# Identity products that nobody reads, in the waits of TensorE of a gated attention and feed-forward block

## The chip, the cores and the metric

The kernel runs on one core of one Trainium2 chip. The metric is the time of one execution on the device, in microseconds, and lower is better. A core has TensorE (PE, with its weight loads shown as PEld), VectorE (DVE), ScalarE (ACT), GpSimd (POOL) and SyncE (SP, which issues the transfers here). Each engine takes its own instructions in order, and waits on semaphores for the others.

## The reference

Two batches of 1024 rows of 256 numbers go through cross-attention with 8 heads over a context of 154 rows, and then through a feed-forward block with quantised products and a convolution of three taps. Cut to what matters:

```python
def attention(q, k, v, attention_weight, gamma, beta):
    scores = jnp.einsum('bhqd,bhkd->bhqk', qh, kh)
    probs = jax.nn.softmax(scores, axis=-1)
    rank = jnp.argsort(jnp.argsort(-attention_weight, axis=-1), axis=-1)
    probs = probs * (rank < 32)                 # the 32 largest of each row of 154 are kept
    probs = probs / (jnp.sum(probs, axis=-1, keepdims=True) + 1e-5)
    out = jnp.einsum('bhqk,bhkd->bhqd', probs, vh)
    return layernorm(out) * gamma + beta

def ffn(x, w1, conv_w, conv_b, w2):
    h = bit_linear(x, w1)                       # rows to 8 bits, weights to -1, 0, 1
    h = silu(depthwise_conv1d(h, conv_w, conv_b))
    return bit_linear(h, w2)

x = x + tanh(g_xattn) * attention(layernorm(x), ctx, ctx, fside, gamma, beta)
x = x + tanh(g_ffn) * ffn(layernorm(x), w1, conv_w, conv_b, w2)
```

## The kernel before

The 2048 rows are 16 tiles of 128 (NT = 16, LAST = 15). The code of each engine is a list of its own: a function `one(i)` is called for i from 0 (or a little below) to 15, with pieces of several tiles in it, and a hand-written tail follows. The order of the work on an engine is that of its code; the engines meet at semaphores alone.

VectorE looks for the 32 largest of 8 x 154 weights of each row: four rounds of eight MAX8 (L1255) and eight MATCH_REPLACE8 (L1261) in each tile. At the head of its `one(i)` stands `attention_out(i - 2)` (L1276 to L1284), which reads the product of tile i - 2 from PSUM (`ps_o`) and so waits for TensorE's `attend`. In the middle stands `largest_in(i - 2)` (L1320), which waits for ScalarE's `normalise_x` (`xn`, L1059).

TensorE's `one(i)` runs, in this order: the second half of the convolution of tile i - 4 (`convolve`, L746 and L749: plain float32 products of 128 columns), turns of `zi` (L773), the first half of the convolution, the scores of tile i for four heads (L675), the turn of tile i - 1's exponentials for four heads (`exT_turn`, L692 and L693, into `ps_b`), the second product of tile i - 5 (`second_product`, L785), the turn for the other four heads, the turn of `xi` (L798), a product that spreads the row scales (`scale_row`, L807), the first product (L818), the attention products (`attend`, L708 and L712, into `ps_o`), the turn of the next queries (L722) and the scores of the other four heads. A turn is written `pe.transpose`, with the identity `ident` as one operand; `pe.matmul` is a plain product.

Before the second turn TensorE waits for ScalarE's copy of the first (`exT`, L973), since both go through `ps_b`; before the turn of `xi` for ScalarE (`xi`, L1013); before `scale_row` for GpSimd (`dqdiag`, L523). The first tiles have more waits, since ScalarE and GpSimd prepare weights and constants there: the context's keys are turned at the start (L644, after the transfer of `ctx_rem`) and, for the second batch, at i = 3, where ScalarE then copies them (`copy_keys`, L910, the last step sets `kT_copied` to 16) ahead of its own work on the row.

PSUM is full. Of `ps_o` (512 columns) the attention's result takes columns 0 to 263, the second product 0 to 255, and the second batch's keys columns 0 to 153 and 256 to 409 for a short time.

Of the kernel before, what the change touches and what calls it, by code (L numbers as in the profile page):

```python
# [20 lines left out]
P = 128  # L21
# [12 lines left out]
def gated_block(nc, x, ctx_in, fside, g_xattn, g_ffn, gamma, beta, w1, conv_w, conv_b, w2, out):  # L34
    B, S, D = x.shape
    _, H, _, S2 = fside.shape
# [6 lines left out]
    G = 2  # L43
    HG = H // G
# [9 lines left out]
    with ExitStack() as stack:  # L54
        def sb(name, shape, dt=F32):
            return stack.enter_context(nc.sbuf_tensor(name, shape, dt))

        def pb(name, shape, dt=F32):
            return stack.enter_context(nc.psum_tensor(name, shape, dt))

        def sem(name):
            return stack.enter_context(nc.semaphore(name))
# [98 lines left out]
        ident = sb("ident", [P, P])  # L161
# [11 lines left out]
        ps_a = pb("ps_a", [P, 2, 512])  # L173
        ps_b = pb("ps_b", [P, 2, 512])
        ps_o = pb("ps_o", [P, 512])
# [4 lines left out]
        def exT_ps(t, g):  # L180
            pair = ps_s if t == NT - 1 and g == 0 else ps_b
            return pair[:, :, :].rearrange("p b n -> p (b n)")[:, 0:(HG + 1) * P].rearrange("p (h n) -> p h n", n=P)
# [13 lines left out]
        def dqr_ps(t):  # L196
            return ps_s[:, 1, 0:P] if t == LAST else ps_m[:, 0:P]

        def kT_ps(b, g):
            return ps_m[:, 0:S2] if b == 0 and g == 0 else ps_o[:, 256 * (b * g):256 * (b * g) + S2]  # L200

        LAST = NT - 1
# [15 lines left out]
        ident_step = sem("ident_step")  # L218
# [5 lines left out]
        kT_copied = sem("kT_copied")  # L224
# [39 lines left out]
        o_used = sem("o_used")  # L264
# [32 lines left out]
        th_done = sem("th_done")  # L297
# [15 lines left out]
        ADDED = NT - 5  # L313
# [3 lines left out]
        def live(t):  # L317
            return 0 <= t < NT
# [4 lines left out]
        def since(eng, s, n):  # L323
            if n > 0:
                eng.wait_ge(s, n)
# [310 lines left out]
        @block.tensor  # L636
        def _(pe):

            pe.wait_ge(ctx_loaded, 32)
            pe.wait_ge(ident_step, 3)  # L640

            def turn_keys(b, g):
                keys = kT_ps(b, g)
                pe.transpose(keys[:, 0:P], ctx_main[:, b, g * P:g * P + P], ident[:])  # L644
                pe.transpose(keys[:, P:S2], ctx_rem[:, b, g * P:g * P + P], ident[0:REM, 0:REM]).then_inc(kT_done, 1)

            for g in range(G):
                turn_keys(0, g)
            pe.wait_ge(kT_copied, HG)

            def weights_sum(k):
                pe.wait_ge(wabs_done, k + 1)
                pe.matmul(ps_a[:, k, 0:1], ones[:], wabs[:, k:k + 1], start=True, stop=True).then_inc(wsum_done, 1)
# [25 lines left out]
            def exT_turn(t, g):  # L679
                v = t % 2  # L680
                pe.wait_ge(rem_done, 2 * t + g + 1)
                pe.wait_ge(keep_done, 2 * t + g + 1)
                if g == 0 and t < LAST:
                    since(pe, h_copied, t - 1)
                elif g == 0:
                    pe.wait_ge(exp_done, H * NT)
                elif t < LAST:
                    pe.wait_ge(exT_copied, 2 * t + 1)
                else:
                    pe.wait_ge(h_copied, t - 1)  # L690
                for j in range(HG):
                    pe.transpose(exT_ps(t, g)[:, j], ex[:, v, HG * g + j, 0:P], ident[:])  # L692
                pe.transpose(exT_ps(t, g)[:, HG], ex_rem[:, v, HG * g:HG * g + HG].rearrange("p h k -> p (h k)"),  # L693
                             ident[:]).then_inc(exT_done, 1)
# [81 lines left out]
            def second_product(s):  # L776
                pe.wait_ge(ziT_copied, s + 1)

                pe.wait_ge(o_used, min(s + 4, NT) if s < ADDED else NT)
                if s > ADDED:  # L780
                    pe.wait_ge(res_done, s)
                else:
                    since(pe, h2_scaled, s)
                for c in range(HC):
                    mm = pe.matmul(h2_ps, ziT[:, c], w2T[:, c], start=(c == 0), stop=(c == HC - 1))  # L785
                mm.then_inc(h2_done, 1)

            def turn_xi(t):

                pe.wait_ge(xi_done, t + 1)  # L790
                if t < 3:
                    pe.wait_ge(qT_copied, t + 3)
                elif t < LAST - 1:
                    pe.wait_ge(ziT_copied, t - 2)
                else:
                    pe.wait_ge(dqr_copied, t)
                for g in range(DC):
                    tr = pe.transpose(m16[:, g * P:g * P + P], xi[:, g * P:g * P + P], ident_h[:])  # L798
                tr.then_inc(xiT_done, 1)

            def scale_row(t):
                pe.wait_ge(dqd_done, t + 1)
                if t == LAST:
                    pe.wait_ge(exT_copied, 2 * NT)
                else:
                    pe.wait_ge(xiT_copied, t + 1)
                pe.matmul(dqr_ps(t), ones[:], dqdiag[:], start=True, stop=True).then_inc(dqr_done, 1)  # L807

            def first_product(t):
# [9 lines left out]
                                       start=(d == 0), stop=(d == DC - 1))  # L819
                mm.then_inc(h_done, 1)  # L820

            def one(i):
                t, r, s, y, f = i - 1, i - 2, i - 5, i - 4, i + 1
                if live(y):
                    convolve(y, 1)
                if live(s):
                    turn_zi(s)
                if live(y):
                    convolve(y, 0)
                if live(i):  # L830
                    scores(i, 0)
                if i == 3:
                    pe.wait_ge(o_used, 2)
                    for g in range(G):
                        turn_keys(1, g)
                if live(t):
                    exT_turn(t, 0)
                if live(s):
                    second_product(s)
                if live(t):  # L840
                    exT_turn(t, 1)
                if i == LAST:
                    scores(LAST, 1)
                    attend(t, 1)
                    attend(t, 0)
                if live(r):
                    turn_xi(r)
                    scale_row(r)
                    first_product(r)
                if live(t) and i < LAST:  # L850
                    attend(t, 1)
                    attend(t, 0)
                if i == 0:
                    weights_sum(0)
                if live(f):
                    turn_q(f)
                if i == 0:
                    weights_sum(1)
                if live(i) and i < LAST:
                    scores(i, 1)  # L860
                if i in (1, 2):
                    weights_turn(i - 1)

            for i in range(-1, NT):
                one(i)
# [617 lines left out]
```

## Time and profile before

| | |
|---|---|
| median of 3 runs | 388.6 us (388.39 to 389.92) |
| the profiled execution, its own time | 390.02 us |
| its span, from the first to the last instruction | 388.2 us |
| mean granted clock of TensorE | 0.847 of full speed |
| busy in the span | PE 76%, PEld 64%, DVE 88%, ACT 72%, POOL 69% |

The granted clock has two levels here: 1.00, which is 2.4 GHz, and 0.50, which is 1.2 GHz. A stretch with a number between them lay partly at either. In a row of the order of time, the number in brackets is the idle time of the engine just ahead of the row's first instruction, with what ended it. A float32 product of TensorE stands as two records.

### The profile page before, as it was taken

What the parts mean: (1) busy time and instruction counts of PE and PEld (TensorE: products, weight loads), DVE (VectorE), ACT (ScalarE), POOL (GpSimd) and SP (SyncE); (2) the same over time, 40 slices, a digit from 0 to 9 for tenths busy, and PEclk for the clock granted to TensorE, in tenths of its full rate; (3) what the DMA queues carried; (4) which work ended last, traced back from release to release, by engine and by line L of the source; (5) the groups of instructions that cost most, each with busy time, mean ns of one, the idle gap of its engine ahead of it and who ended that gap; (6) DMA issues with size and microseconds to landing.
All of it is one profiled execution on the core that took longest, in us unless ns stands there. A gap on an engine that the chain in (4) does not pass through costs nothing.

```text
span 388.2 us, 7718 instructions
## 1 busy us (share of the span) xinstructions
PE 294.2 (76%) x1997; PEld 250.4 (64%) x1997; DVE 343.0 (88%) x1719; ACT 280.2 (72%) x692; POOL 268.7 (69%) x528
## 2 busy tenths in 40 slices
PE   1445749639889787979698969696988699769873
PEld 0224628328788676867586848484977589668772
DVE  3999987947989999999999999999899988967870
ACT  2875868557768988697868898988697967821663
POOL 6286266364768788697869788888778778564920
PEclk9999965555968997799869999998699958977996
DMA  7970202002020010202020202020203000000001
GB/s 225 244 218 11 65 0 68 0 0 68 1 67 2 16 52 18 62 16 66 16 66 15 66 15 67 7 74 3 79 1 80 1 16 0 3 14 15 0 29 41
DMA packets 26746, 17.53 MB, mean 45 GB/s; under 512 B 3608, under 2 KB 26700, under 8 KB 26703
## 3 DMA queue, kind: packets, MB, share of 16 engines
q1 hardware_dynamic: 26703, 17.05, 16.0%
q8 instruction: 16, 0.26, 0.3%
q14 instruction: 27, 0.22, 0.2%
HBM read 14.95 MB, written 2.10 MB: 44 GB/s over the span
## 4 chain that ended last, share of the span: by engine, by line
DVE 44%; PE 25%; POOL 11%; ACT 10%; issue 7%; DMA 1%; SPq 1%; POOLq 0%; DVEq 0%; ACTq 0%
DVE wk L1261 19%; DVE top L1255 16%; PE ps_o L712 7%; PE ps_a L749 5%; PE ps_b L818 3%; DVE negmax L1245 3%; DVE amax L1325 3%; PE ps_o L708 2%; PE ps_s L675 2%; ACT ex L967 2%; POOL rstd L420 2%; POOL ex L440 2%; PE ps_m L807 1%; DMA ctx_rem<-in_ctx_dram 1%; ACT kbd L910 1%
## 5 line engine op out<-in xcount | busy, mean ns | idle before, releaser
L1261 DVE MATCH_REPLACE8 wk<-top,wk 128x154 f32<-128x154 f32 x384 | 111.2, 302 | 0.0
L1255 DVE MAX8 top<-wk 128x8 f32<-128x154 f32 x384 | 88.8, 303 | 0.0
L749 PEld LDWEIGHTS ps_a<-diag,hid 128*128 128x128 f32 x648 | 84.0, 206 | 3.3 <-issue 2.1
L749 PE MATMUL ps_a<-diag,hid 128*128 128x128 f32 x648 | 83.6, 289 | 0.0
L675 PE MATMUL ps_s<-kbd,qT 128*128 128x308 f32 x128 | 53.1, 550 | 12.1 <-ACT ex L967 10.8
L692 PE MATMUL ps_b<-ident,ex 128*128 128x128 f32 x124 | 22.1, 307 | 36.7 <-ACT exT L973 15.2
L967 ACT ACTIVATE ex<-ps_s,negmax 128x154 f32<-128x154 f32 x128 | 47.7, 387 | 0.7 <-DVE negmax L1245 0.7
L712 PEld LDWEIGHTS ps_o<-vmain,exT 128*128 128x128 f32 x256 | 46.7, 272 | 0.0
L692 PEld LDWEIGHTS ps_b<-ident,ex 128*128 128x128 f32 x124 | 15.3, 156 | 46.6 <-issue 42.2
L712 PE MATMUL ps_o<-vmain,exT 128*128 128x33 f32 x256 | 45.3, 333 | 0.0
L675 PEld LDWEIGHTS ps_s<-kbd,qT 128*128 128x128 f32 x128 | 28.1, 243 | 23.1 <-ACT ex L967 15.2
L1261 DVE MATCH_REPLACE8 wk<-top,wt 128x154 f32<-128x154 f32 x128 | 37.1, 303 | 0.0
L448 POOL TENSOR_TENSOR hid<-hraw,dqrow 128x1024 f32<-128x1024 f32 x14 | 33.0, 2361 | 5.2 <-ACT hraw L1077 5.2
L1255 DVE MAX8 top<-wt 128x8 f32<-128x154 f32 x128 | 30.0, 305 | 5.9 <-DMA wt<-in_fside_Bx8xSxS_dram 5.8
L440 POOL TENSOR_TENSOR ex<-ex,keep 128x512 f32<-128x512 f32 x30 | 34.9, 1163 | 0.0
L1261 DVE MATCH_VALUE_LOAD wk<-top,wk 128x8 f32 x384 | 30.6, 80 | 0.0
L420 POOL TENSOR_TENSOR rstd<-vareps,mhalf_col 128x1 f32<-128x1 f32 x48 | 27.1, 564 | 3.8
L463 POOL TENSOR_TENSOR z<-th,yrow 128x1024 f32<-128x1024 f32 x12 | 28.3, 2358 | 0.6 <-ACT th L1034 0.6
L973 ACT ACTIVATE exT<-ps_b 128x640 f32<-128x640 f32 x31 | 21.6, 697 | 9.4 <-PE ps_b L693 9.3
L1245 DVE TENSOR_REDUCE negmax<-ps_s 128x4 f32<-128x616 f32 x32 | 25.0, 781 | 2.0 <-PE ps_s L675 2.0
L967 ACT ACTIVATION_READ_ACCUMULATOR ex<-ps_s,negmax 128x1 f32 x128 | 26.4, 206 | 0.0
L818 PE MATMUL ps_b<-xiT,w1T 128*128 128x128 bf16 x256 | 22.5, 258 | 0.2 <-ACT xiT L1071 0.2
(175 smaller groups left out, 673.1 us busy)
## 6 DMA issues: line engine op xcount, KB each, us to landing
wt<-in_fside_Bx8xSxS_dram SPq DMA_DIRECT2D x15, 616.0 KB, 4.4
out_dram<-res SPq DMA_DIRECT2D x16, 128.0 KB, 1.7
xs<-in_x_dram SPq DMA_DIRECT2D x1, 1536.0 KB, 8.7
hid<-in_L_ffn_w_dram SPq DMA_DIRECT2D x1, 1024.0 KB, 7.4
hid<-in_L_ffn_w_dram SPq DMA_DIRECT2D x2, 512.0 KB, 8.6
wt<-in_fside_Bx8xSxS_dram SPq DMA_DIRECT2D x4, 154.0 KB, 3.0
xs<-in_x_dram SPq DMA_DIRECT2D x2, 256.0 KB, 4.0
ctx_main<-in_ctx_dram SPq DMA_DIRECT2D x1, 256.0 KB
```

Of the source, the lines that this page charges most:

```text
L420: pool.tensor_tensor(rstd[:, k:k + 1], vareps[:, k:k + 1], mhalf_col[:], ALU.pow).then_inc(rstd_done[k], 1)
L440: pool.tensor_tensor(ex[:, v, heads, 0:P], ex[:, v, heads, 0:P], keep[:, heads, 0:P], ALU.mult).then_inc(keep_done, 1)
L448: pool.tensor_tensor(hid[:, :, col:col + P], hraw[:], dqrow[:].unsqueeze(1).to_broadcast([P, HC, P]), ALU.mult).then_inc(hid_done, 1)
L675: mm = pe.matmul(ps_s[:, n, 0:2 * S2], qT[:, g], kb[:, n * 2 * S2:(n + 1) * 2 * S2], start=True, stop=True)
L692: pe.transpose(exT_ps(t, g)[:, j], ex[:, v, HG * g + j, 0:P], ident[:])
L712: mm = pe.matmul(o_ps[:, h], exT[:, g, j], vmain[:, batch(t), h], start=False, stop=(j == HG - 1))
L749: mm = pe.matmul(y[:, c * P:c * P + P], hid[:, c, col + k:col + k + P], diag[:, c, k], start=False, stop=(k == 2 and c == 4 * n + 3))
L818: mm = pe.matmul(h_ps[:, c], w1T[:, d, c * P:c * P + P], xiT[:, d], start=(d == 0), stop=(d == DC - 1))
L967: act.activation(ex[:, u, h, 0:S2], sc_v[:, j // 2, j % 2], ACT.Exp, bias=negmax[:, u, h:h + 1], accum_out=zsum[:, u, h:h + 1]).then_inc(e ...
L1245: dve.tensor_reduce(negmax[:, u, HG * g:HG * g + HG].rearrange("p (a h) -> p a h", a=2), sc_v, AX, ALU.max, negate=True).then_inc(max_done, 1)
L1255: step(dve.max(top8[:, h], src[:, u, h]))
L1261: ins = dve.match_replace(wk[:, u, h], top8[:, h], src[:, u, h], KNOCKED)
```

## The change

TensorE gets a helper, `keep_warm(n, rows)`, that issues n plain products of the float32 identity with itself into a piece of PSUM that nobody reads. It is called in these places: 14 products ahead of the wait for the context, 10 ahead of the wait for the first queries, 4 and 7 around the second weight sum; in `one(i)` for i from 1 to 4 at five places (`warm_early`, numbers in WARM_EARLY: ahead of the convolution and the scores, ahead of either turn of the exponentials, after the second one, and between the turn of `xi` and `scale_row`); and from then on, for i from 5 to 14, 5 behind the second product, 3 behind the second turn of the exponentials and 3 behind the turn of `xi` (5 alone for i = 15). These are 254 products in all. No instruction of another engine is changed, and none of TensorE's other instructions is moved against another.

```diff
         @block.tensor
         def _(pe):
 
+            WARM_KEYS, WARM_FRONT = 14, 10
+            WARM_EARLY = ((4, 7), (15, 10, 5, 2, 2), (9, 10, 4, 2, 2), (12, 11, 6, 2, 2), (0, 0, 8, 2, 2))
+            WARM_PRODUCT, WARM_ROWS, WARM_SCALE = 5, 3, 3
+
+            def keep_warm(n, rows):
+
+                for _ in range(n):
+                    mm = pe.matmul(rows, ident[:], ident[:], start=True, stop=True)
+                return mm if n else None
+
+            pe.wait_ge(ident_step, 3)
+            keep_warm(WARM_KEYS, ps_b[:, 0, 0:P])
             pe.wait_ge(ctx_loaded, 32)
-            pe.wait_ge(ident_step, 3)
...
             for g in range(G):
                 turn_keys(0, g)
+            keep_warm(WARM_FRONT, ps_b[:, 0, 0:P])
             pe.wait_ge(kT_copied, HG)
...
                 for c in range(HC):
                     mm = pe.matmul(h2_ps, ziT[:, c], w2T[:, c], start=(c == 0), stop=(c == HC - 1))
+                if s < ADDED:
+                    mm = keep_warm(WARM_PRODUCT, warm_o) or mm
                 mm.then_inc(h2_done, 1)
...
+            warm_o = ps_o[:, 3 * P:4 * P]
+            warm_y = ps_a[:, 0, 0:P]
+
+            def warm_early(i, place):
+                if 1 <= i <= 4:
+                    since(pe, o_used, i - 1)
+                    if i == 3 and place > 0:
+                        pe.wait_ge(kT_copied, HG * B * G)
+                    keep_warm(WARM_EARLY[i][place], warm_o)
+
             def one(i):
                 t, r, s, y, f = i - 1, i - 2, i - 5, i - 4, i + 1
+                warm_early(i, 0)
                 if live(y):
                     convolve(y, 1)
...
+                warm_early(i, 1)
                 if live(t):
                     exT_turn(t, 0)
                 if live(s):
                     second_product(s)
+                warm_early(i, 2)
                 if live(t):
                     exT_turn(t, 1)
+                warm_early(i, 3)
+                if live(s) and i < LAST:
+                    pe.wait_ge(th_done, y + 1)
+                    keep_warm(WARM_ROWS, warm_y)
...
                 if live(r):
                     turn_xi(r)
+                    warm_early(i, 4)
+                    if live(s) and i < LAST:
+                        keep_warm(WARM_SCALE, warm_y)
                     scale_row(r)
                     first_product(r)
...
                 if i == 0:
+                    keep_warm(WARM_EARLY[0][0], ps_b[:, 0, 0:P])
                     weights_sum(1)
+                    keep_warm(WARM_EARLY[0][1], ps_b[:, 0, 0:P])
```

How the products stand among TensorE's instructions is seen at two places. The first is the second batch's keys, at i = 3 of the first tiles. Before, on PE (`ps_b` and `ex` are the turn of the exponentials):

```order
L644 MATMUL ps_o<-ident,ctx_main 128x128 [waits o_used]
L645 MATMUL ps_o<-ident,ctx_rem 128x26
L644 MATMUL ps_o<-ident,ctx_main 128x128
L645 MATMUL ps_o<-ident,ctx_rem 128x26
L692 MATMUL ps_b<-ident,ex 128x128 [waits h_copied,keep_done,rem_done]
L692 MATMUL ps_b<-ident,ex 128x128 x3
L693 MATMUL ps_b<-ident,ex_rem 128x128
L692 MATMUL ps_b<-ident,ex 128x128 [waits exT_copied,keep_done,rem_done]
```

And of the changed kernel, on PE at the same place, where L646 is the line of `keep_warm`:

```order
L655 MATMUL ps_o<-ident,ctx_main 128x128 [waits o_used]
L656 MATMUL ps_o<-ident,ctx_rem 128x26
L655 MATMUL ps_o<-ident,ctx_main 128x128
L656 MATMUL ps_o<-ident,ctx_rem 128x26
L646 MATMUL ps_o<-ident 128x128 [waits kT_copied,o_used]
L646 MATMUL ps_o<-ident 128x128 x10
L704 MATMUL ps_b<-ident,ex 128x128 [waits h_copied,keep_done,rem_done]
L704 MATMUL ps_b<-ident,ex 128x128 x3
L705 MATMUL ps_b<-ident,ex_rem 128x128
L646 MATMUL ps_o<-ident 128x128 [waits kT_copied,o_used]
L646 MATMUL ps_o<-ident 128x128 x5
L704 MATMUL ps_b<-ident,ex 128x128 [waits exT_copied,keep_done,rem_done]
```

Eleven products stand between the keys and the first turn, and start only when ScalarE has copied the keys; six more stand between the two turns. The second place is a later tile, from the second product to the first product. Before, on PE:

```order
L785 MATMUL ps_o<-w2T,ziT 128x256 [waits h2_scaled,o_used,ziT_copied]
L785 MATMUL ps_o<-w2T,ziT 128x256 x7
L692 MATMUL ps_b<-ident,ex 128x128 [waits exT_copied,keep_done,rem_done]
L692 MATMUL ps_b<-ident,ex 128x128 x3
L693 MATMUL ps_b<-ident,ex_rem 128x128
L798 MATMUL ps_m<-ident_h,xi 128x128 [waits ziT_copied,xi_done]
L798 MATMUL ps_m<-ident_h,xi 128x128
L807 MATMUL ps_m<-dqdiag,ones 128x128 [waits xiT_copied,dqd_done]
```

And of the changed kernel, on PE at the same place:

```order
L797 MATMUL ps_o<-w2T,ziT 128x256 [waits h2_scaled,o_used,ziT_copied]
L797 MATMUL ps_o<-w2T,ziT 128x256 x7
L646 MATMUL ps_o<-ident 128x128 x5
L704 MATMUL ps_b<-ident,ex 128x128 [waits exT_copied,keep_done,rem_done]
L704 MATMUL ps_b<-ident,ex 128x128 x3
L705 MATMUL ps_b<-ident,ex_rem 128x128
L646 MATMUL ps_a<-ident 128x128 [waits th_done]
L646 MATMUL ps_a<-ident 128x128 x2
L812 MATMUL ps_m<-ident_h,xi 128x128 [waits ziT_copied,xi_done]
L812 MATMUL ps_m<-ident_h,xi 128x128
L646 MATMUL ps_a<-ident 128x128 x3
L821 MATMUL ps_m<-dqdiag,ones 128x128 [waits xiT_copied,dqd_done]
```

Each of the three waits of the later tile has products ahead of it; the three into `ps_a` wait for ScalarE to have read the convolution's result there (`th_done`).

## Rows read from the trace of the kernel before

**Rows 1.** The page: the span, and the granted clock in 40 equal slices.
```profile
span 388.2 us, 7718 instructions
PEclk9999965555968997799869999998699958977996
```

**Rows 2.** DVE in order of time: start, duration, instruction, idle time before it and releaser.
```profile
55.87 0.42 DVE L1320 TENSOR_REDUCE amax<-xn 128x1 f32<-128x256 f32 x1 [1.76 <-ACT xn L1059]
66.09 0.17 DVE L1276 SCALAR_TENSOR_TENSOR den<-zsum,ps_o 128x8 f32<-128x8 f32 x1 [2.73 <-PE ps_o L712]
...
83.30 0.42 DVE L1320 TENSOR_REDUCE amax<-xn 128x1 f32<-128x256 f32 x1 [5.62 <-ACT xn L1059]
93.47 0.16 DVE L1276 SCALAR_TENSOR_TENSOR den<-zsum,ps_o 128x8 f32<-128x8 f32 x1 [2.69 <-PE ps_o L712]
114.92 0.17 DVE L1276 SCALAR_TENSOR_TENSOR den<-zsum,ps_o 128x8 f32<-128x8 f32 x1 [1.46 <-PE ps_o L712]
...
155.70 0.16 DVE L1276 SCALAR_TENSOR_TENSOR den<-zsum,ps_o 128x8 f32<-128x8 f32 x1 [0.91 <-PE ps_o L712]
...
196.34 0.17 DVE L1276 SCALAR_TENSOR_TENSOR den<-zsum,ps_o 128x8 f32<-128x8 f32 x1 [0.76 <-PE ps_o L712]
...
277.32 0.16 DVE L1276 SCALAR_TENSOR_TENSOR den<-zsum,ps_o 128x8 f32<-128x8 f32 x1 [1.30 <-PE ps_o L712]
...
318.49 0.16 DVE L1276 SCALAR_TENSOR_TENSOR den<-zsum,ps_o 128x8 f32<-128x8 f32 x1 [1.30 <-PE ps_o L712]
329.73 0.80 DVE L1245 TENSOR_REDUCE negmax<-ps_s 128x4 f32<-128x616 f32 x1 [1.54 <-PE ps_s L675]
...
350.01 0.16 DVE L1276 SCALAR_TENSOR_TENSOR den<-zsum,ps_o 128x8 f32<-128x8 f32 x1 [2.41 <-PE ps_o L712]
```

**Rows 3.** Busy time of each engine in stretches, then granted clock and transfers.
```profile
86.70:93.40 6.70, 6.70 (x39) 6.64 (x40) 4.08 (x22) 5.14 (x15) 2.73 (x3) 0.50 0.21 45
98.60:104.60 6.00, 6.00 (x48) 5.45 (x47) 6.00 (x34) 3.17 (x11) 4.55 (x10) 1.00 0.00 0
104.60:108.50 3.90, 1.10 (x9) 0.70 (x8) 3.90 (x24) 3.90 (x8) 2.91 (x8) 1.00 0.00 0
108.50:114.90 6.40, 6.40 (x39) 6.39 (x40) 4.95 (x22) 4.61 (x14) 4.43 (x4) 0.52 0.21 44
225.00:231.00 6.00, 2.80 (x22) 2.06 (x23) 6.00 (x36) 5.84 (x10) 4.81 (x12) 1.00 0.00 1
```

**Rows 4.** PE in order of time, the row scales of two tiles, the attention's last products of one.
```profile
86.69 0.79 PE L807 MATMUL ps_m<-dqdiag,ones 128*128 128x128 f32 x2 [0.77 <-POOL dqdiag L523]
...
230.77 0.49 PE L807 MATMUL ps_m<-dqdiag,ones 128*128 128x128 f32 x2 [0.87 <-POOL dqdiag L523]
...
233.38 0.98 PE L712 MATMUL ps_o<-vmain,exT 128*128 128x33 f32 x8
```

**Rows 5.** PE in order of time, the two halves of a convolution.
```profile
96.18 3.98 PE L749 MATMUL ps_a<-diag,hid 128*128 128x128 f32 x24
...
100.22 2.84 PE L749 MATMUL ps_a<-diag,hid 128*128 128x128 f32 x24
```

**Rows 6.** PE in order of time, two other waits of the later tile.
```profile
228.15 0.63 PE L692 MATMUL ps_b<-ident,ex 128*128 128x128 f32 x4 [1.61 <-ACT exT L973]
...
229.61 0.29 PE L798 MATMUL ps_m<-ident_h,xi 128*128 128x128 f16 x2 [0.72 <-ACT xi L1013]
```

**Rows 7.** PE in order of time, first tiles: a turn, the scores ahead of the keys, the next turn.
```profile
35.01 1.09 PE L692 MATMUL ps_b<-ident,ex 128*128 128x128 f32 x4 [2.21 <-POOL ex L440]
...
71.95 2.42 PE L675 MATMUL ps_s<-kbd,qT 128*128 128x308 f32 x4 [1.65 <-ACT ex L967]
...
81.68 1.09 PE L692 MATMUL ps_b<-ident,ex 128*128 128x128 f32 x4 [6.22 <-issue]
```

**Rows 8.** ACT in order of time, the first tiles.
```profile
61.85 1.02 ACT L1077 ACTIVATE hraw<-ps_b 128x1024 f32<-128x1024 f32 x1 [1.03 <-PE ps_b L818]
...
75.49 2.50 ACT L910 ACTIVATE kbd<-ps_o 32x154 f32<-32x154 f32 x8 [3.60 <-PE ps_o L645]
```

## Prediction

> **What bounds the kernel now.** I read the page first, then VectorE in order of time, then TensorE's clock in stretches, then TensorE in order of time where VectorE waits for it.
>
> The span is 388.2 us and the profiled execution took 390.02 us [rows 1]; VectorE is busy for most of it, and each idle stretch of VectorE in the tiles is time that the end gets later by. Those stretches are the thing to count [rows 2]. Eight of them stand ahead of `attention_out`, which waits for TensorE's last attention product: 2.73, 2.69, 1.46, 0.91, 0.76, 1.30, 1.30 and, in the tail, 2.41 us. Two stand ahead of `largest_in` and wait for ScalarE's normalised row (1.76 and 5.62 us), and one waits for the scores of the last tile (1.54 us).
>
> The reader is to see next that the eight have a clock in common. From 86.7 to 93.4 us TensorE worked without a break at the low level (0.50), and from 98.6 to 104.6 at the high one [rows 3]. The same work, from the spreading of the row scales to the last attention product, takes from 86.69 us until VectorE goes on at 93.47, 6.8 us, at the low level [rows 2, 4], and from 230.77 to 234.36 us, 3.6 us, at the high one [rows 4]. So a tile that meets the low level hands over 3.2 us late. Between 196.34 and 277.32 us rows 2 have no wait for the attention at all, and there the page's clock stands at 9 in slice after slice [rows 1].
>
> What did TensorE do before it fell? From 104.6 to 108.5 us it was busy for 1.10 of 3.90 us, waiting for ScalarE's copy, for `xi` and for `dqdiag`; the next stretch, busy throughout, has 0.52 [rows 3]. The same place in a later tile, 2.80 of 6.00 us busy, kept 1.00 [rows 3]. So this stretch is close to the edge: it lets the clock fall in some tiles and not in others.
>
> One trap: the page shows 9 for the first 50 us [rows 1], but four turns took 1.09 us at 35.01 us and 0.63 us in a later tile [rows 6, 7]. By its durations TensorE ran at the low level there; the row shows full speed ahead of the first recorded change. So the low level reaches from the start to 98.6 us.
>
> **The change, part by part.** All of it is added work on TensorE; the question is what the added products cost, and what the clock gives back.
>
> *The price of a product.* It has the form of the convolution's: float32, 128 x 128, two records. Twelve of those take 2.84 us at the high level [rows 5], so 0.237 us each; at half the clock I estimate twice that, 0.47 us.
>
> *The later tiles.* Five products are 1.18 us ahead of a wait of 1.61 us; three are 0.71 us ahead of one of 0.72 and 0.71 ahead of one of 0.87 [rows 4, 6]. At the high level they fit, and cost nothing: what hides them is the wait for ScalarE and GpSimd, which do not see them. The result of the second product is signalled 1.18 us later, and ScalarE takes it up only behind its copy for the first product, after the row at 230.77, some 4 us on; that is hidden too. Without the cover (low level) they overrun by 0.74, 0.69 and 0.54 us, 2.0 us a tile. The stretch before the attention would be busy for about 2.6 us more of its 4 to 6. I take it that the clock then stays up in all later tiles, since nearly the same stretch without products already kept it in some. What that gives: the waits at 155.70, 196.34, 277.32 and 318.49 go whole (3.2 us is more than any of them): 0.91 + 0.76 + 1.30 + 1.30 = 4.27 us. The wait for the last scores follows a convolution that began at the low level, and goes too: 1.54 us.
>
> *The first tiles.* Here the low level lasts from the start. Ahead of the convolution's first half the clock was low; during that half (3.98 us, the second half takes 2.84) it rose [rows 5]. Those are products of the added form, one behind the other, and the added runs of 14, 15, 10 or 12 are such runs too; so I take it that they raise the clock within the first microseconds and again wherever it was lost. Then:
> - Up to 60 us ScalarE and GpSimd set the end, TensorE has only short turns on that chain; the four turns at 35.01 give 0.46 us [rows 6, 7]. I take 0.5 us of the 1.76 us wait at 55.87, whose rest is not TensorE's.
> - The wait at 66.09 goes whole: 2.73 us against 3.2.
> - The wait of 5.62 us at 83.30 is a chain through ScalarE: it copies the first product late (1.03 us of waiting, [rows 8]), which puts its exponentials late; the scores of the next tile follow them (2.42 us [rows 7]), then the turned keys, for which ScalarE waits 3.60 us, and its copies of 2.50 us [rows 8]. VectorE comes to this place 3.2 us earlier, by the two terms above. The chain gains 1.0 us at the copy of the first product, since TensorE's part there halves, beside the 0.5 us; at the high level the scores give half of 2.42, 1.2 us, and the key turns some 0.6 us (an estimate, four turns as in rows 7). That is 3.3 us. So the wait stays as long as it is, and counts for nothing: from below, if the clock is low there, 1.8 us are lost, and from above 0.3 are won.
> - The wait at 93.47 goes whole, 2.69 us.
> - The wait at 114.92 goes whole, 1.46 us: the convolution ahead of it is no longer half at the low level either.
>
> *New waits.* TensorE waits for `o_used` at the head of `one(i)` for i up to 4, and for the copied keys before the eleven products of i = 3. Queued behind are the convolution and the scores, and there the turn of the exponentials. At i = 3 the eleven start after ScalarE's copies end (77.99 us by rows 8) and take 2.6 us; the turn stands at 81.68 us [rows 7], 3.7 us behind the copies; covered at the high level, late by 1.5 us at the low one (11 x 0.47 = 5.2).
>
> *The tail* behind i = 15 gets no product. Its wait of 2.41 us at 350.01 also has the low level in it; whether the clock falls there depends on when the tail comes, and I take nothing, with 2.4 us as the bound of a gain and 1 us as that of a loss.
>
> The sum: 0.5 + 2.73 + 0 + 2.69 + 1.46 + 4.27 + 1.54 = 13.2 us. The profiled execution took 390.02 us, so 376.8 us; it lay 1.4 us above the median of the runs shown, from which the sum gives 375.4. I say 376.
>
> **A rule weighed.** TensorE did not rise between 86.7 and 93.4 us though it was busy in all of it [rows 3]. The Trainium skill, "TensorE: Matmul & The Clock Gate", Part 4: PE-mode transpose, says that a transpose does not count as busy for the gate the way a product does. The stretch that precedes the fall in this trace is made of turns, which agrees; if the identity products were counted as turns are, the last rival below would be the forecast and the sum its time. They are issued as plain products, like the convolution's, during which the clock did rise, so I go by the row.
>
> **The rivals.**
> - *The clock is lost at i = 3.* Between the scores and the keys, and again until the copies are done, TensorE has nothing: no product stands between the key turns and the 2.5 us of copies. If the clock falls there, the eleven and six products run at 0.47 us, the turn is 1.5 us late and the second one about 1 us more, and the attention of that tile is slow: 2.69 us not won and 2.5 us lost, and perhaps the 1.46. 376.8 + 5.2 = 382.0, or 383.5. For it: 6.22 us without work on TensorE at that place [rows 7]. Against: eleven products in a row follow.
> - *The products are too few in the later tiles.* It stays a matter of chance which tile loses the clock. 4.27 and 1.54 are not won: 382.6 us. For it: even with them, turns and small products fill most of the stretch. Both together come to about 388, no change.
> - *Nothing to see.* The clock rises, but VectorE then waits for ScalarE or GpSimd in place of TensorE. They keep 72 and 69 per cent busy, and in the tile without the wait VectorE had none for them; so I see this only in the first tiles, where 5.62 us are left standing already. If the waits at 66.09, 93.47 and 114.92 were passed on whole, 2.73 + 2.69 + 1.46 = 6.9 us would not be won: 383.7 us.
> - *Slower.* The identity products do not raise the clock. Then each costs 0.47 us, each later tile is a low one and 2.0 us later: the hand-over, today 0.76 to 1.46 us late in a low tile, is about 3.1 us late in ten tiles, 31 us, in place of the 5.8 us of today. 390 + 31 - 6 = 415 us, and more for the first tiles. It decides as soon as the last products of the first run of 14 still take 0.47 us.
>
> **How the numbers follow.** Forecast 0.62 (its own range 373.5 to 379), the clock lost at i = 3 0.14, too few in the later tiles 0.12, no change 0.05 (both at once, or the waits passed on), slower 0.07. The predicted time is that of the forecast. The lower end is 376 less the tail's 2.4 and 1.1 us for the first tiles' bounds, 372.5; the upper end takes in the first two rivals, 383. A change within 0.5%, 1.9 us, is about what a measurement of this kernel cannot tell from none; the cases give 0.88 for faster, 0.05 for the same and 0.07 for slower.
>
> **What would show it.** In the profile after: products of 0.237 us from the second half of the first run on; a granted clock of 1.00 from there to the tail, with no 0.5 in the slices of the page; no wait of VectorE for the attention ahead of the tail; a wait near 5.6 us before the `largest_in` of i = 3 still there; TensorE's waits ahead of the two turns and the row scales shorter by what the products take, and ScalarE and GpSimd unmoved. It is wrong if the clock still falls in a later tile, if the products of i = 3 stand at 0.47 us, or if VectorE's waits for TensorE have become waits for ScalarE.

## The result: 377.3 us, and the profile after

The changed kernel takes 377.31 us (median of 4 runs, 374.39 to 378.22) against 388.5 us of before (4 runs, 385.93 to 389.92): a ratio of 0.9713, with a 95% interval from 0.9668 to 0.9759. The profiled execution took 377.03 us, against 390.02. The two differ by 13.0 us and the medians by 11.2, since the profiled execution of before is slower than each of its four runs and that of the changed kernel lies near its median. Two of the ten runs of the kernel with the waits alone (391.23 and 391.77 us, over 1.5% above the fastest of them) are in the slow state and are left out below; all others are fast runs.

The page, its span and the granted clock in 40 slices, to be held against [rows 1]:

```profile
span 375.2 us, 8738 instructions
PEclk9889599999999999999999999999999999957985
```

From the sixth slice to the 35th every slice reads 9; before, 15 of these 30 read less [rows 1]. A 9 still hides a short fall: one of 3.4 us lies across the eighth and ninth slice, as shown below. VectorE in order of time (the same view as [rows 2]; L1356 is `largest_in`, L1312 the head of `attention_out`, L1433 and L1369 stand in the tail):

```profile
54.24 0.42 DVE L1356 TENSOR_REDUCE amax<-xn 128x1 f32<-128x256 f32 x1 [1.35 <-ACT xn L1095]
78.78 0.42 DVE L1356 TENSOR_REDUCE amax<-xn 128x1 f32<-128x256 f32 x1 [5.56 <-ACT xn L1095]
...
334.81 0.16 DVE L1312 SCALAR_TENSOR_TENSOR den<-zsum,ps_o 128x8 f32<-128x8 f32 x1 [2.31 <-PE ps_o L724]
...
341.90 1.22 DVE L1433 TENSOR_TENSOR hid<-ps_b,dqrow 128x1024 f32<-128x1024 f32 x1 [1.13 <-PE ps_b L832]
...
348.04 1.22 DVE L1433 TENSOR_TENSOR hid<-ps_b,dqrow 128x1024 f32<-128x1024 f32 x1 [1.71 <-PE ps_b L832]
...
368.73 0.48 DVE L1369 SCALAR_TENSOR_TENSOR res<-ps_o,dq,xs 128x256 f32<-128x256 f32 x1 [4.47 <-PE ps_o L797]
```

Between 78.78 and 330.7 us the view shows no wait of VectorE. The seven waits for the attention ahead of the tail are gone, and that for the last scores; what is left in the tiles, behind the first transfers, is the two waits for ScalarE. The times at which VectorE comes to the same instruction, in one profiled execution of each kernel, give each term of the sum (`new` is what the row adds to the one above):

| VectorE comes to | before | after | earlier by | of this, new | forecast |
|---|---|---|---|---|---|
| `largest_in` of tile 0 | 55.87 | 54.24 | 1.63 | 1.63 | 0.5 |
| attention of tile 1 | 66.09 | 61.65 | 4.44 | 2.81 | 2.73 |
| `largest_in` of tile 1 | 83.30 | 78.78 | 4.52 | 0.08 | 0 |
| attention of tile 2 | 93.47 | 86.19 | 7.28 | 2.76 | 2.69 |
| attention of tile 3 | 114.92 | 106.08 | 8.84 | 1.56 | 1.46 |
| attention of tile 13 | 318.49 | 305.02 | 13.47 | 4.63 | 4.27 |
| scores of the last tile | 329.73 | 314.64 | 15.09 | 1.62 | 1.54 |
| attention of tile 15 | 350.01 | 334.81 | 15.20 | 0.11 | 0 |
| end of the span | 388.2 | 375.2 | 13.0 | -2.2 | 0 |

For the last row, VectorE's waits ahead of the same two instructions in the tail of before, where L1397 and L1333 are what L1433 and L1369 are here:

```profile
361.48 1.23 DVE L1397 TENSOR_TENSOR hid<-ps_b,dqrow 128x1024 f32<-128x1024 f32 x1 [1.07 <-PE ps_b L818]
...
381.90 0.48 DVE L1333 SCALAR_TENSOR_TENSOR res<-ps_o,dq,xs 128x256 f32<-128x256 f32 x1 [3.60 <-PE ps_o L785]
```

The products of a later tile, on TensorE in order of time (the view of [rows 4] and [rows 6]; L646 is `keep_warm`, two records to a product):

```profile
116.20 1.28 PE L646 MATMUL ps_o<-ident 128*128 128x128 f32 x10
117.97 0.63 PE L704 MATMUL ps_b<-ident,ex 128*128 128x128 f32 x4 [0.49 <-ACT exT L1009]
...
118.55 0.83 PE L646 MATMUL ps_a<-ident 128*128 128x128 f32 x6
119.44 0.28 PE L812 MATMUL ps_m<-ident_h,xi 128*128 128x128 f16 x2
119.56 0.89 PE L646 MATMUL ps_a<-ident 128*128 128x128 f32 x6
120.59 0.49 PE L821 MATMUL ps_m<-dqdiag,ones 128*128 128x128 f32 x2
...
123.21 0.97 PE L724 MATMUL ps_o<-vmain,exT 128*128 128x33 f32 x8
```

The five products end 0.49 us before the turn behind them, which waits for ScalarE's copy; the two groups of three leave almost nothing of their gaps. The last attention product ends at 124.18 us, and VectorE reads it at 125.99. The first tiles and the tail, on TensorE:

```profile
1.66 5.05 PE L646 MATMUL ps_b<-ident 128*128 128x128 f32 x28 [1.66 <-POOL ident L386]
...
73.61 4.23 PE L646 MATMUL ps_o<-ident 128*128 128x128 f32 x22 [2.67 <-ACT kbd L946]
77.67 0.60 PE L704 MATMUL ps_b<-ident,ex 128*128 128x128 f32 x4
...
79.68 0.63 PE L704 MATMUL ps_b<-ident,ex 128*128 128x128 f32 x4
...
333.02 1.76 PE L724 MATMUL ps_o<-vmain,exT 128*128 128x33 f32 x8
...
370.61 1.89 PE L797 MATMUL ps_o<-w2T,ziT 128*128 128x256 bf16 x8 [1.12 <-ACT ziT L1043]
```

The eleven products at 73.61 us run at the low level for the most part. So do the tail's attention (1.76 us, against 0.98 at the high level [rows 4]) and the last second product (1.89 us, against 1.05 with products in the tail, below). Three stretches of the changed kernel, busy time by engine and then the clock:

```profile
36.00:46.00 10.00, 9.03 (x45) 7.72 (x45) 9.93 (x53) 8.98 (x19) 1.98 (x8) 0.50 0.25 65
74.00:77.00 3.00, 3.00 (x16) 3.00 (x16) 0.00 (x0) 1.65 (x5) 1.77 (x4) 0.53 0.00 0
116.00:121.00 5.00, 4.30 (x37) 3.74 (x35) 5.00 (x30) 4.91 (x9) 3.95 (x10) 1.00 0.00 2
```

So the clock was lost again in the first 80 us, from 35.9 to 46.1 us and from 73.4 to 76.8 us among others; the stretch of the later tiles is busy for 4.30 of 5.00 us now and keeps it (before, 2.80 of 6.00 where it was kept, and 1.10 of 3.90 where it was then lost [rows 3]). The first of the three shows something else: TensorE was busy for 9.03 of 10.00 us there, with attention products, scores and a weight sum among others, and stayed at 0.50. It rose only at 46.1 us, in the identity products that begin at 45.02. Being busy did not by itself bring the high level there, and neither did it from 86.7 to 93.4 us of before, busy throughout at 0.50 [rows 3].

### The profile page after: what moved, and what is told of

Its sections match the earlier page's. It is cut to its first block, busy times and chain, and to the rows that moved or that the text cites. A ratio compares the mean times of both kernels' runs of the same rounds, so it can differ in the third digit from the quotient of the medians.

```text
span 375.2 us, 8738 instructions
## 1 busy us (share of the span) xinstructions
PE 319.6 (85%) x2505; PEld 280.5 (75%) x2505; DVE 341.4 (91%) x1719; ACT 281.4 (75%) x692; POOL 268.6 (72%) x528
## 4 chain that ended last, share of the span: by engine, by line
DVE 61%; ACT 11%; POOL 10%; PE 9%; issue 7%; DMA 1%; SPq 1%; DVEq 0%; ACTq 0%; POOLq 0%
DVE wk L1297 28%; DVE top L1291 21%; DVE negmax L1281 4%; DVE amax L1361 4%; ACT ex L1003 2%; PE ps_a L761 2%; POOL ex L440 1%; POOL rstd L420 1%; PE ps_o L797 1%; PE ps_o L724 1%; ACT kbd L946 1%; POOL diag L527 1%; ACT wtern L968 1%; DVE amax L1356 1%; DMA ctx_rem<-in_ctx_dram 1%
## 5 line engine op out<-in xcount | busy, mean ns | idle before, releaser
L761 PEld LDWEIGHTS ps_a<-diag,hid 128*128 128x128 f32 x648 | 79.3, 197 | 0.9
L761 PE MATMUL ps_a<-diag,hid 128*128 128x128 f32 x648 | 79.5, 280 | 0.0
L687 PE MATMUL ps_s<-kbd,qT 128*128 128x308 f32 x128 | 41.5, 448 | 6.3 <-ACT ex L1003 4.1
L646 PE MATMUL ps_o<-ident 128*128 128x128 f32 x318 | 42.5, 285 | 2.7 <-ACT kbd L946 2.7
L646 PEld LDWEIGHTS ps_o<-ident 128*128 128x128 f32 x318 | 40.1, 201 | 3.3 <-issue 2.7
L704 PE MATMUL ps_b<-ident,ex 128*128 128x128 f32 x124 | 19.4, 279 | 19.8 <-issue 8.3
L724 PEld LDWEIGHTS ps_o<-vmain,exT 128*128 128x128 f32 x256 | 34.4, 208 | 0.0
L724 PE MATMUL ps_o<-vmain,exT 128*128 128x33 f32 x256 | 34.3, 281 | 0.0
L704 PEld LDWEIGHTS ps_b<-ident,ex 128*128 128x128 f32 x124 | 13.1, 141 | 28.0 <-issue 24.7
L687 PEld LDWEIGHTS ps_s<-kbd,qT 128*128 128x128 f32 x128 | 22.2, 194 | 15.4 <-ACT ex L1003 10.1
```

Of the source, the lines that this page charges most:

```text
L646: mm = pe.matmul(rows, ident[:], ident[:], start=True, stop=True)
L687: mm = pe.matmul(ps_s[:, n, 0:2 * S2], qT[:, g], kb[:, n * 2 * S2:(n + 1) * 2 * S2], start=True, stop=True)
L724: mm = pe.matmul(o_ps[:, h], exT[:, g, j], vmain[:, batch(t), h], start=False, stop=(j == HG - 1))
L761: mm = pe.matmul(y[:, c * P:c * P + P], hid[:, c, col + k:col + k + P], diag[:, c, k], start=False, stop=(k == 2 and c == 4 * n + 3))
```

## The experiments

Theory 1 is the prediction's: the gain is the high level of TensorE ahead of VectorE's waits, the products cost nothing since they run in waits, and each stretch of little work needs its own. Every kernel was timed beside the kernel before, whose median was between 386.65 and 388.99 us then. L-numbers differ by a few lines from kernel to kernel; `ratio` is against before, with its 95% interval.

### The first tiles alone, the later tiles alone, the waits alone

The products of the later tiles are left out:

```diff
-            WARM_PRODUCT, WARM_ROWS, WARM_SCALE = 5, 3, 3
+            WARM_PRODUCT, WARM_ROWS, WARM_SCALE = 0, 0, 0
```

> Only the products of the first tiles (up to i = 4) are left; the later tiles have none. Theory 1 (the gain is TensorE's high level at VectorE's waits, and each low stretch needs its own products): the first tiles keep their gain, about 8 us at the attention of tile 3, but the clock falls again ahead of the attention in some of the later tiles, VectorE's waits of 0.8 to 1.3 us come back in three to five of them, and with the last scores' 1.5 us about 5 us are lost against the changed kernel: 382 us. Rival (once the clock is up, the kernel's own products keep it up): no wait comes back, 377 us.

Measured: 382.0 us (379.92 to 384.89), ratio 0.9882 (0.9819 to 0.9945). The waits for the attention came back, as the waits of VectorE show (sum, times, longest; six of the seven in the later tiles, 0.34 to 1.30 us, one in the tail):

```profile
DVE den L1312 <- PE ps_o L724: 7.0, 7, 2.2
```

The clock fell six times between 121 and 307 us, each time ahead of one of the six. Theory 1 holds, though the wait for the last scores, which I had counted in, did not come back in this execution. How much is lost differs from run to run, and goes with the clock: its mean is 0.896 of full speed in the fastest of the four runs and 0.872 in the slowest.

Only the later products are left:

```diff
-            WARM_KEYS, WARM_FRONT = 14, 10
+            WARM_KEYS, WARM_FRONT = 0, 0
-            WARM_EARLY = ((4, 7), (15, 10, 5, 2, 2), (9, 10, 4, 2, 2), (12, 11, 6, 2, 2), (0, 0, 8, 2, 2))
+            WARM_EARLY = ((0, 0), (0, 0, 0, 0, 0), (0, 0, 0, 0, 0), (0, 0, 0, 0, 0), (0, 0, 0, 0, 0))
```

> Only the products from i = 5 on are left, with the new semaphore waits of the first tiles but no product there. Theory 1: the first 95 us stay at the low level as before, with VectorE's waits of about 2.7, 5.6 and 2.7 us; from there no wait but that of the tail: 5.8 us gained against before, 382 to 383 us. Rival (the later products only matter because the first ones raised the clock): as before, 388 us. Rival (the first tiles give nothing on the chip that the later ones do not): 377 us.

Measured: 382.78 us (381.75 to 383.89), ratio 0.9882 (0.9842 to 0.9922). VectorE's waits, by sum, times and longest:

```profile
DVE amax L1356 <- ACT xn L1095: 8.4, 2, 6.6
DVE den L1312 <- PE ps_o L724: 7.3, 4, 2.9
```

The four for the attention are 0.43, 1.50 and 2.86 us in the first tiles and 2.50 us in the tail; from 94 us to the tail there is none. So either half stands by itself, each 1.2% of the time, and together 2.9%: they add up within their intervals.

With both edits at once no product is left, and the new semaphore waits stay.

> The changed kernel with every product taken out and its semaphore waits left in. Theory 1 (the new waits are covered, all of the gain is the products'): the time of before, a ratio of 1.00, with VectorE's waits for the attention as before. Rival (part of the gain, or a hidden loss, is in the waits): off by 1 us or more either way.

Measured: 388.8 us (median of eight runs, 385.17 to 390.67) against 388.16, ratio 1.0 (0.995 to 1.0049). The waits cost and give nothing that shows: the gain is the products'.

### Do turns serve as well as products?

Each product is replaced by two turns of the identity:

```diff
-                for _ in range(n):
-                    mm = pe.matmul(rows, ident[:], ident[:], start=True, stop=True)
+                for _ in range(2 * n):
+                    mm = pe.transpose(rows, ident[:], ident[:])
```

> Each identity product is replaced by two identity turns (the same operands, issued as transposes), which take about as long as one product in float32: 0.22 us at the high level. Theory 1 with the rule of the Trainium skill that a transpose does not count as busy for the gate: the clock does not rise in the first run, the turns take twice as long and overrun the waits, every later tile is low and late; over 395 us. Rival (any work that keeps TensorE busy holds the clock): 377 us, as with products.

Measured: 376.34 us (374.57 to 377.56), ratio 0.9727 (0.9677 to 0.9777): the time is the rival's, and turns serve as well. That any work would do, as the rival has it, is not shown; from 36 to 46 us of the changed kernel other work did not. The clock of the page, the second run of turns, and a stretch within that run:

```profile
PEclk9869699989999999999999999999999999968996
```

```profile
9.13 4.02 PE L646 MATMUL ps_b<-ident 128*128 128x128 f32 x20
```

```profile
9.20:9.40 0.20, 0.20 (x2) 0.20 (x2) 0.20 (x3) 0.20 (x1) 0.00 (x0) 0.50 0.96 323
9.60:12.60 3.00, 3.00 (x17) 3.00 (x16) 3.00 (x17) 2.25 (x8) 0.45 (x2) 0.52 1.08 357
12.80:13.10 0.30, 0.30 (x4) 0.12 (x2) 0.30 (x3) 0.00 (x0) 0.22 (x2) 1.00 1.08 321
```

Nothing but turns ran on TensorE from 9.13 to 13.15 us, and during them the clock went from 0.50 to 1.00; in the later tiles turns held it there. The second kernel does it in bfloat16, in the later tiles alone, with four turns for a product:

```diff
+            def keep_turning(n, rows):
+                for _ in range(4 * n):
+                    mm = pe.transpose(rows.bitcast(BF16)[:, 0:P], ident_bf[:], ident_bf[:])
+                return mm
...
-                    mm = keep_warm(WARM_PRODUCT, warm_o) or mm
+                    mm = keep_turning(WARM_PRODUCT, warm_o)
```

> In the later tiles each float32 product is replaced by four bfloat16 turns of the identity (0.057 us each at the high level, by the turned weights' row of 16 in 1.07 us), the first tiles keep their products. Theory 1 (what kept the clock up in the run with float32 turns was that TensorE was busy): no fall in the later tiles, 377 us. Rival (the rule of the Trainium skill on transposes, which measures them in bfloat16): falls come back as without later products, 382 us.

Measured: 377.56 us (375.09 to 378.01), ratio 0.9699 (0.9648 to 0.975). No fall in the later tiles:

```profile
PEclk9879699789999999999999999999999999956985
```

```profile
116.92 1.28 PE L652 MATMUL ps_o<-ident_bf 128*128 128x128 bf16 x20
```

The Trainium skill, "TensorE: Matmul & The Clock Gate", Part 4: PE-mode transpose, says that transposes do not count as busy for the gate as products do. Here turns in float32 raised the clock and held it, those in bfloat16 held it, and the times are those of products; the measurement decides. Whether turns in bfloat16 alone would also raise it, no run shows.

### More and fewer products

Twice the products in the later tiles:

```diff
-            WARM_PRODUCT, WARM_ROWS, WARM_SCALE = 5, 3, 3
+            WARM_PRODUCT, WARM_ROWS, WARM_SCALE = 10, 6, 6
```

> The changed kernel with twice the products in each later tile: 10, 6 and 6 in place of 5, 3 and 3. Theory 1 (the products run in waits, and what overruns is covered by the 1.8 us between TensorE's last attention product and VectorE's reading of it): the three overruns are about 0.5, 0.6 and 0.4 us, 1.5 us in all, less than 1.8, so VectorE still waits for nothing: 377 to 378 us. Rival (each product costs its time): 11 x 0.224 us in ten tiles, 25 us more, 402 us. Between them, if other chains follow the late copies: 379 to 383 us.

Measured: 377.34 us (374.9 to 377.68), ratio 0.9708 (0.9643 to 0.9773). One tile of it, on TensorE and then on VectorE:

```profile
117.26 2.40 PE L646 MATMUL ps_o<-ident 128*128 128x128 f32 x20
119.49 0.60 PE L704 MATMUL ps_b<-ident,ex 128*128 128x128 f32 x4
...
121.49 1.56 PE L646 MATMUL ps_a<-ident 128*128 128x128 f32 x12
122.89 0.39 PE L821 MATMUL ps_m<-dqdiag,ones 128*128 128x128 f32 x2
...
125.40 0.97 PE L724 MATMUL ps_o<-vmain,exT 128*128 128x33 f32 x8
```

```profile
127.03 0.16 DVE L1312 SCALAR_TENSOR_TENSOR den<-zsum,ps_o 128x8 f32<-128x8 f32 x1
```

All three waits are gone from TensorE, the hand-over comes at 126.37 us, 0.66 us ahead of VectorE in place of 1.81: the overrun is 1.15 us, less than my 1.5, and covered. 115 more products, 26 us of work at 0.224 us each, cost nothing.

The five behind the second product alone:

```diff
-            WARM_PRODUCT, WARM_ROWS, WARM_SCALE = 5, 3, 3
+            WARM_PRODUCT, WARM_ROWS, WARM_SCALE = 5, 0, 0
```

> The changed kernel with the 5 products behind the second product alone in each later tile; the two short gaps around the turn of xi are empty. Theory 1, that the whole low-activity stretch has to be filled: the clock falls again in some tiles, fewer than without any product, 379 to 381 us. Rival (the largest gap is enough): no fall in the later tiles, 377 us.

Measured: 379.62 us (379.45 to 380.21), ratio 0.9783 (0.9713 to 0.9853). VectorE waits for the attention again:

```profile
DVE den L1312 <- PE ps_o L724: 5.0, 4, 2.6
```

Three of these are in later tiles (0.95, 0.82 and 0.59 us), with 1.36 us for the last scores, 3.7 us in all. The products in the longest gap alone are not enough here; those in the short gaps are needed too.

### The lost clock at i = 3

Ten products more stand between the turned keys and ScalarE's copies:

```diff
                     for g in range(G):
                         turn_keys(1, g)
+                    pe.wait_ge(h_copied, 1)
+                    keep_warm(10, ps_b[:, 0, 0:P])
```

> The changed kernel with 10 more products between the turned keys of the second batch and ScalarE's copies, where the clock falls at 73.7 us in the changed kernel. Theory 1 (that fall costs nothing, since the second turn of the exponentials is on time and VectorE's wait of 5.6 us there is ScalarE's): the fall goes and the time stays, 377 us. Rival (the first rival of the prediction, the lost clock at i = 3 costs): 1 to 3 us less.

Measured: 376.18 us (374.25 to 377.68), ratio 0.9689 (0.9623 to 0.9755), not to be told from the changed kernel. TensorE and VectorE there:

```profile
71.57 4.11 PE L646 MATMUL ps_b<-ident 128*128 128x128 f32 x20
75.51 2.62 PE L646 MATMUL ps_o<-ident 128*128 128x128 f32 x22
```

```profile
79.49 0.42 DVE L1358 TENSOR_REDUCE amax<-xn 128x1 f32<-128x256 f32 x1 [5.58 <-ACT xn L1097]
```

The fall did not go, against my expectation: it came at 71.6 us, in the ten products, and was over by 75 us, so that the eleven ran at the high level. VectorE's wait is 5.58 us, as in the changed kernel (5.56). This kernel does not show what a run without any fall there would take; the last kernel below does.

### Products in the tail

The tail gets products as well, at four places:

```diff
             convolve(NT - 4, 1, (0, 1))
+            pe.wait_ge(exp_done, H * NT)
+            keep_warm(12, ps_s[:, 0, 0:P])
             exT_turn(LAST, 1)
...
-            for s in (NT - 3, NT - 2, LAST):
+            for s, n in ((NT - 3, 6), (NT - 2, 8), (LAST, 3)):
                 turn_zi(s)
+                keep_warm(n, ps_s[:, 0, 0:P])
                 second_product(s)
```

> The changed kernel with products in the tail as well: 12 ahead of the last tile's first turn of exponentials (a wait of 3.1 us on VectorE) and 6, 8 and 3 ahead of the last three second products. Theory 1: the low level from 329 to 342 us and from 364 us to the end goes, VectorE's wait of 2.3 us for the last attention shrinks by 2 us, the last second products take 1.05 us in place of 1.9 us; 3 to 5 us less than the changed kernel, 373 us. Rival (the tail is bound by VectorE, ScalarE and GpSimd, and the products stand in the way): 377 to 379 us.

Measured: 373.5 us (372.96 to 373.62), ratio 0.9654 (0.9615 to 0.9694). TensorE's twelve products and last second product, and VectorE's reading of the last attention:

```profile
326.11 2.84 PE L646 MATMUL ps_s<-ident 128*128 128x128 f32 x24
...
367.82 1.05 PE L797 MATMUL ps_o<-w2T,ziT 128*128 128x256 bf16 x8 [0.39 <-ACT ziT L1046]
```

```profile
333.36 0.16 DVE L1315 SCALAR_TENSOR_TENSOR den<-zsum,ps_o 128x8 f32<-128x8 f32 x1 [0.23 <-PE ps_o L724]
```

The wait of 2.31 us is 0.23, and from there to the end of the span it is 38.2 us in place of 40.4. A fall was left at 353 us, behind TensorE's wait of 2.74 us for GpSimd's taps; the next kernel fills that:

```diff
             second_product(NT - 5)
+            pe.wait_ge(dqr_copied, NT)
+            keep_warm(10, ps_s[:, 1, 3 * P:4 * P])
             turn_taps(NT - 3)
```

> The kernel with products in the tail, and 10 more ahead of the turned taps, where TensorE waits 2.7 us for GpSimd and the clock then falls from 353 to 357 us. Theory 1: the last convolution takes 2.84 us in place of 4.02, VectorE's wait of 2.3 us for the turned zi shrinks by 1.2 us or more: 372 us. Rival (GpSimd's taps set the tail): 373.5 us as without them.

Measured: 372.06 us (371.92 to 372.42), ratio 0.9587 (0.953 to 0.9644), the fastest kernel of the study.

```profile
349.25 2.40 PE L646 MATMUL ps_s<-ident 128*128 128x128 f32 x20
352.15 0.66 PE L773 MATMUL ps_s<-ident,hraw 128*128 128x128 f32 x4 [0.51 <-POOL hraw L566]
...
353.75 2.84 PE L761 MATMUL ps_b<-diag,hid 128*128 128x128 f32 x24
```

The last convolution takes 2.84 us, as expected (4.02 without the ten). With the ten products of i = 3 beside these:

> The fastest kernel so far (products in the tail too, and ahead of the turned taps) with 10 products between the second batch's keys and their copies. Theory 1 (no wait of VectorE there is TensorE's): 372 us as without them. Rival: 1 us less.

Measured: 372.63 us (371.88 to 373.02), ratio 0.9579 (0.9531 to 0.9628): the same as without them. This time no fall is left between 46.5 and 370 us, and VectorE's wait at that place is still there:

```profile
46.50:370.00 323.50, 284.84 (x2392) 250.61 (x2391) 302.80 (x1497) 251.00 (x622) 244.30 (x467) 1.00 0.12 31
```

```profile
80.19 0.42 DVE L1363 TENSOR_REDUCE amax<-xn 128x1 f32<-128x256 f32 x1 [5.59 <-ACT xn L1102]
```

With the fall (5.56 us) and without it (5.59 us) the wait is the same: the clock lost at i = 3 does not set the time.

## Why the prediction was right, and where its steps missed

The forecast of 376 us and its direction held, and so did the mechanism ahead of the tail: the clock kept up in the later tiles, VectorE's waits for TensorE went whole, the products cost nothing. Two of its terms were mis-sized, and they nearly cancelled. By its steps:

- **The waits for the attention, and the last scores** (2.73, 2.69, 1.46, 4.27 and 1.54 us): they came as 2.81, 2.76, 1.56, 4.63 and 1.62. Right, each a little more than the wait alone.
- **The wait of 5.62 us that stays**: it is 5.56. Right, and worth saying why it could be told: VectorE and the chain through ScalarE came earlier by the same. The two amounts were both too small, 3.2 and 3.3 us forecast and 4.4 and 4.5 measured, for the same reason, the next step.
- **The term up to 60 us** was mis-sized: 0.5 us, measured 1.63. VectorE's waits for its first transfers took 5.3 us in place of 5.8, which is no part of the change; a wait of 0.49 us for the scores of tile 1, which I had not put into the sum, went; and the wait at 54.24 is 1.35 in place of 1.76. Part of it is this execution's: in the nine other kernels with products in the first tiles VectorE comes to that instruction at 54.45 to 55.62 us, 0.25 to 1.42 us earlier than before.
- **The tail, taken as nothing**, was the step that failed: it is 2.2 us longer, outside the bound of 1 us that I gave a loss. The clock is low there from 329.4 to 343.1 us and from 363.6 us on, where before it was so from 344.3 to 354.6 and from 381.9. So VectorE's wait for the attention stays (2.31 us, 2.41 before). Behind it VectorE waits 1.13 and 1.71 us for the last two first products, where only the last was waited for, 1.07 us, and 4.47 us ahead of the last but one of the second ones, which was 3.60. That it is the clock is shown by the two kernels with products in the tail: 3.8 and 5.2 us less than the changed kernel, by their medians. The 2.2 us are no fixed price of the change, though. From VectorE's reading of the last attention to the end took 40.4 us here and 38.2 before, and 37.0 to 40.7 us in the eight other kernels with the same tail; 37.0 in the one with ten products at i = 3, whose clock there is low from 331.0 to 337.8 us and from 371.9 on. Where the low stretches fall in an unfilled tail differs, and the term should have been a range of that width.
- **"A granted clock of 1.00 from there to the tail"** missed in the first tiles: low from 15.4 to 22.2, 35.9 to 46.1 and 73.4 to 76.8 us, and the fifth slice of the page reads 5. The first rival's condition came true, then, and with it in part one of my signs of being wrong: the clock was lost at i = 3, the eleven products took 4.23 us in place of 2.6 (0.38 us each), and the turn came at 77.67 us. But the second turn was on time (79.68 us; 84.19 before, 4.5 us earlier as VectorE is), and the clock was up again for the attention, so its price of 5.2 us was not paid. The low stretches that cost time in these traces are those at whose end VectorE waits for TensorE.
- **Price and cover.** A product took 0.22 to 0.24 us at the high level, as forecast. That twice as many are free as well shows how large the cover is.
- **The last rival** rested on a rule by which turns would not count. They do here, so the distinction that I drew between products and turns decided nothing. The stretch ahead of the fall agreed with the rule only in that it held turns; TensorE was also idle there for 2.80 of 3.90 us [rows 3].

Terms that were too large and too small made up for each other: 2.0 us more up to the last attention, 2.2 us less behind it. The forecast stood nearer to the time than its steps did, and that part of its nearness is luck.

## What to carry to other kernels

Look at the clock ahead of the waits that set the end, not at its mean: where TensorE hands over late, compare the same rows at both levels, and fill the waits ahead of them with work that ends before the awaited thing comes. Such filling cost nothing here as long as the waits and the slack behind them held it; which gaps have to be filled has to be measured, and the longest alone was not enough. Do not leave out the tail, which no loop covers: here it was worth 5 us by the medians, and each half of the change by itself 4.6 us (1.2%).

## What the runs showed of the hardware

- Turns in float32 raise and hold the clock here, and turns in bfloat16 hold it in the later tiles (376.34 and 377.56 us, beside 377.31 with products).
- A busy TensorE can stay at the low level: 9.03 of 10.00 us busy at 0.50 in the changed kernel, 6.70 of 6.70 us before [rows 3].
- The spread from run to run goes with the clock: three runs of the changed kernel (377.03 to 378.22 us) have a mean granted clock of 0.939 or 0.940, its fastest (374.39 us) 0.963. Four kernels with products or turns in all tiles but not in the tail lie 2.8 to 3.8 us apart within four runs (374.39 to 378.22, 374.9 to 377.68, 374.57 to 377.56, 374.25 to 377.68), the one with the tail filled throughout 0.5 us (371.92 to 372.42), and the one without any product 5.5 us (385.17 to 390.67). An unfilled tail does not always spread so: the kernel with the five products alone lies 0.8 us apart (379.45 to 380.21).
- The granted clock reads 1.00 ahead of the first recorded change, whatever the level: in the changed kernel too, where the first 28 records take 5.05 us (0.36 us a product, in part the low level's) under a reading of 1.00. Durations of a known instruction tell the level there.
